# First half's scaled exponentials and inverse guesses in the free halves of the transposing PSUM banks, two channel tiles interleaved on VectorE

## What was changed

- FIRST's scaled exponentials `ea` and its inverse guess are written to the half of the turn bank that the transposes don't use, and its scaled products `kva` to acc[3]; products and scans of denominator and numerator get places of their own, so that channel tile c's product and scan can run between tile c-1's refinement and numerator on VectorE.
- The dequantisation of weight block 0 moves from VectorE to ScalarE and GpSimd, the low part of the first low-rank columns from VectorE to GpSimd.
- alpha and beta come from ScalarE; the two parameter transfers become one, issued by ScalarE. The order of SyncE's transfers and of GpSimd's and ScalarE's early jobs changes.
- TensorE waits for the refinement (`ref_done`) and no longer for the denominator before it transposes into a turn bank again, it makes weight block 3 after all of FIRST's scans, and SECOND's channel tile 3 is transposed at hidden tile 3 instead of 2.

```
+        def ea_of(js, c):
+            return ea[:] if js == ALL else turn[c % 2][:, other_half(js)]
+        def v_of(js, c):
+            return vin[:, c % 2, c // 2 * HALF:c // 2 * HALF + HALF] if js == FIRST else vin[:, c % 2, columns(js)]
+        def kva_of(js, c):
+            return acc[3][:, den_columns(js, c)] if js == FIRST else kva[:, columns(js)]
...
# SyncE, order of transfers
             for j in FIRST:
                 load_mix(0, j)
-            sp.dma_start(par[:, 0, :], decay).then_inc(par_in, 16)
-            sp.dma_start(par[:, 1, :], first).then_inc(par_in, 16)
-            load_weights(0)
             sp.dma_start(rows_raw, lora_rows).then_inc(lora_in, 16)
             load_v(0, FIRST, 0)
-            load_cols(0)
             for j in SECOND:
                 load_mix(0, j)
+            load_cols(0)
+            load_weights(0)
+            load_v(0, FIRST, 1)
+            load_v(0, FIRST, 2)
             load_weights(1)
-            load_v(0, FIRST, 1)
+            load_v(0, FIRST, 3)
+            for c in range(2):
+                load_half(0, FIRST, c)
             load_weights(2)
-            for c in range(KT):
+            for c in range(2, KT):
                 load_half(0, FIRST, c)
...
# GpSimd
+            ln1(1, SECOND)
+            cols_low_first()
+            pool.wait_ge(cols_first, 1)
+            weight_scale(0)
             weight_scale(1)
             wkv(0, FIRST, 0)
+            residual(0, FIRST, 0)
             weight_scale(2)
-            residual(0, FIRST, 0)
             wkv(0, FIRST, 1)
-            ln1(1, SECOND)
-            weight_scale(3)
             residual(0, FIRST, 1)
             wkv(0, FIRST, 2)
             residual(0, FIRST, 2)
             wkv(0, FIRST, 3)
             residual(0, FIRST, 3)
+            weight_scale(3)
+            ln2(0, FIRST)
             weight_scale(4)
-            ln2(0, FIRST)
             weight_scale(5)
...
# VectorE
             stats1(0, FIRST, [mix[:, j, :] for j in FIRST], FIRST)
-            dequantise(0)
             split_rows()
             stats1(1, SECOND, [mix[:, j, :] for j in SECOND], SECOND)
-            dve.wait_ge(par_done, 2)
-            for c in range(KT):
-                denominator(0, FIRST, c)
-                finish(0, FIRST, c)
-                if c == 0:
-                    cols_lo(0)
+            product(0, FIRST, 0)
+            dve.wait_ge(omega_done, 1)
+            past_sums(0, FIRST, 0)
+            full_sums(0, FIRST, 0)
+            sums(0, FIRST, 0)
+            for c in range(1, KT):
+                product(0, FIRST, c)
+                refine_half(0, FIRST, c - 1)
+                past_sums(0, FIRST, c)
+                refine_rest(0, FIRST, c - 1)
+                numerator(0, FIRST, c - 1)
+                full_sums(0, FIRST, c)
+                sums(0, FIRST, c)
+            refine(0, FIRST, KT - 1)
+            numerator(0, FIRST, KT - 1)
...
# TensorE
             turn_e(FIRST, 0)
             turn_e(FIRST, 1)
-            pe.wait_ge(den_done, 1)
+            pe.wait_ge(ref_done, 2)
             turn_e(FIRST, 2)
             pe.wait_ge(rows_done, 2)
             weights(0)
+            pe.wait_ge(ref_done, 4)
+            turn_e(FIRST, 3)
             turn_x1_first(0)
-            pe.wait_ge(den_done, 2)
-            turn_e(FIRST, 3)
             weights(1)
             turn_x1_first(1)
             weights(2)
             turn_x1_first(2)
-            weights(3)
             turn_x1_first(3)
             pe.wait_ge(e_done, JT)
-            pe.wait_ge(den_done, KT)
+            pe.wait_ge(ref_done, 2 * KT)
             turn_e(SECOND, 0)
             turn_e(SECOND, 1)
+            pe.wait_ge(pasta_done, 3 * KT)
+            weights(3)
...
-                if i in (1, 2):
-                    pe.wait_ge(den_done, KT + i)
-                    turn_e(SECOND, i + 1)
+                if i in (1, 3):
+                    pe.wait_ge(ref_done, 2 * (KT + i // 2 + 1))
+                    turn_e(SECOND, i // 2 + 2)
```

More of the change, by code:

```diff
@@ L75, in h_columns, with other_half, kv_columns, past_columns @@
     return columns(js)
+def other_half(js):
+    return columns(SECOND if js == FIRST else FIRST)
+def kv_columns(js, c):
+    return den_columns(js, c) if js == FIRST else columns(js)
+def past_columns(js, of_v):
+    return other_half(js) if js == FIRST and of_v else columns(js)
 def is_down(n):
@@ L108, in downs_before_hidden, with build @@
     return HT * u + max(i - 2, 0)
-def build(nc, x, x_t, ctx_t, decay, first, q_up, q_dn, w_scales, b_up, b_dn, lora_rows, lora_cols, scratch, out):
+def build(nc, x, x_t, ctx_t, params, q_up, q_dn, w_scales, b_up, b_dn, lora_rows, lora_cols, scratch, out):
     xt = x.rearrange("(n j p) d -> n j p d", p=P, j=JT)
@@ L246, in build @@
         bc_in = sem("bc_in")
+        v_first = [sem(f"v_first{c}") for c in range(KT)]
         v_in = [sem(f"v_in{s}") for s in range(2)]
@@ L255, in build @@
         par_step = sem("par_step")
-        par_done = sem("par_done")
+        omega_done = sem("omega_done")
+        relu_par = sem("relu_par")
+        alpha_done = sem("alpha_done")
+        beta_done = sem("beta_done")
         rows_hi = sem("rows_hi")
@@ L261, in build @@
         cols_done = sem("cols_done")
-        deq_done = sem("deq_done")
+        cols_first = sem("cols_first")
         centred = sem("centred")
@@ L372, in load_v @@
             def load_v(u, js, c):
-                if not (js == FIRST and c < 2):
+                if js != FIRST:
                     sp.wait_ge(kv_done, KT * u + c - 1)
                 cols = columns(js)
-                sp.dma_start(vin[:, c % 2, cols], vt[pair_of(u, js), c, :, cols]).then_inc(v_in[c % 2], 16)
+                sp.dma_start(v_of(js, c), vt[pair_of(u, js), c, :, cols]).then_inc(v_sem(js, c), 16)
             def store(p, par, c):
@@ L564, in hidden_lo, with cols_low_first @@
                                         ALU.subtract).then_inc(hlo_done, 1)
+            def cols_low_first():
+                pool.wait_ge(ln1_done, 2)
+                pool.wait_ge(cols_hi, 1)
+                low = cols[LO:DN, 0, :]
+                nc.gpsimd.tensor_tensor(low, cols_raw[LO:DN, 0, :], low.bitcast(F32),
+                                        ALU.subtract).then_inc(cols_first, 1)
             def weight_scale(n):
@@ L570, in weight_scale @@
                 pool.wait_ge(scale_in[i % 4], 16 * (i // 4 + 1))
-                pool.wait_ge(centred, n - BY_DVE + 1)
+                pool.wait_ge(centred, n + 1)
                 nc.gpsimd.tensor_tensor(raw, raw, scale.broadcast_to([P, D // BLOCK, BLOCK]),
                                         ALU.mult).then_inc(scaled, 1)
-            pool.wait_ge(par_in, 32)
+            pool.wait_ge(par_in, 16)
             pool.wait_ge(const_set, 3)
             nc.gpsimd.tensor_tensor(expo[:, 0, :], base[:], par[:, 0, :], ALU.pow).then_inc(par_step, 1)
+            pool.wait_ge(par_step, 1)
+            nc.gpsimd.tensor_scalar(expo[:, 0, :], expo[:, 0, :], -1.0, None, ALU.mult).then_inc(par_step, 1)
             ln1(0, FIRST)
[L581 to L588, removed]
+            pool.wait_ge(par_step, 2)
+            nc.gpsimd.tensor_tensor(omega[:], base[:], expo[:, 0, :], ALU.pow).then_inc(omega_done, 1)
+            ln1(1, SECOND)
+            cols_low_first()
+            pool.wait_ge(cols_first, 1)
+            weight_scale(0)
             weight_scale(1)
             wkv(0, FIRST, 0)
+            residual(0, FIRST, 0)
             weight_scale(2)
-            residual(0, FIRST, 0)
             wkv(0, FIRST, 1)
-            ln1(1, SECOND)
-            weight_scale(3)
             residual(0, FIRST, 1)
@@ L712, in exp_scaled @@
                     act.wait_ge(et_done, KT * u + c + 1)
-                if js != FIRST or c >= 1:
+                if js == ALL:
                     act.wait_ge(pastb_done, 3 * (KT * u + c))
-                nc.scalar.activation(ea[:, cols], turn[c % 2][:, cols], ACT.Copy, scale=alpha[:, c:c + 1]).then_inc(ea_done, 1)
+                nc.scalar.activation(ea_of(js, c), turn[c % 2][:, cols], ACT.Copy,
+                                     scale=alpha[:, c:c + 1]).then_inc(ea_done, 1)
             def kv_scaled(u, js, c):
-                cols = columns(js)
                 act.wait_ge(kv_done, KT * u + c + 1)
-                if js != FIRST or c >= 1:
+                if js != FIRST:
                     act.wait_ge(pasta_done, 3 * (KT * u + c))
-                nc.scalar.activation(kva[:, cols], kv[:, cols], ACT.Copy,
+                elif c >= 2:
+                    act.wait_ge(pasta_done, 3 * (c - 1))
+                nc.scalar.activation(kva_of(js, c), kv[:, kv_columns(js, c)], ACT.Copy,
                                      scale=alpha[:, c:c + 1]).then_inc(kva_done, 1)
@@ L729, in seed @@
                 if js != ALL:
-                    place = mix[:, js[0]:js[-1] + 1, c * P:(c + 1) * P]
```

(86 more changed lines are left out.)

19 lines of the change are left out of this document (5 added, 14 removed).

## The computation

```
past_b[t] = omega * past_b[t-1] + alpha * exp(k[t-1])          # a scan
past_a[t] = omega * past_a[t-1] + alpha * exp(k[t-1]) * v[t-1] # a scan
y[t] = (past_a[t] + beta * exp(k[t]) * v[t]) / (past_b[t] + beta * exp(k[t]))
x = x + y
x = x + relu(layernorm(x) @ (W_up + A_up B_up) + b_up) @ (W_down + A_dn B_dn) + b_down
```

## Baseline

| | value |
|---|---|
| time, median of 3 (lowest, highest) | 810.88 us (810.38, 811.1) |
| the profiled execution's own time | 811.27 us |
| its span | 809.5 us |
| TensorE busy | 764.6 us (94%) |
| VectorE busy | 546.9 us (68%) |
| ScalarE busy | 334.8 us (41%) |
| GpSimd busy | 328.5 us (41%) |

### Profiler output for the unedited kernel

How to read it: one execution, slowest core, us unless ns; L and a number is a source line. 1 busy time by engine, 2 the same in 40 slices (tenths; PEclk the granted TensorE clock), 3 DMA queues, 4 the chain that set the end, 5 groups by cost and what they waited for, 6 DMA issues and landing times.

```text
span 809.5 us, 10866 instructions
## 1 busy us (share of the span) xinstructions
PE 764.6 (94%) x3708; PEld 634.3 (78%) x3708; DVE 546.9 (68%) x734; ACT 334.8 (41%) x588; POOL 328.5 (41%) x297
## 2 busy tenths in 40 slices
PE   1488889899999999999999999999999999999998
PEld 1487888898888888888888888888888888888886
DVE  6778589869974799459874798559965798530001
ACT  4577664544333442434333433443343433432121
POOL 4659644427332454217432453216422544211221
PEclk9999999999999999999999999999999999999999
DMA  7264432034100530042100430052101400010001
GB/s 227 80 201 141 121 87 71 27 97 139 53 0 6 177 104 0 0 146 87 52 0 25 156 104 0 0 174 74 37 0 45 150 13 0 0 53 0 1 2 52
DMA packets 34606, 54.68 MB, mean 68 GB/s; under 512 B 8112, under 2 KB 10160, under 8 KB 34576
## 3 DMA queue, kind: packets, MB, share of 16 engines
q1 hardware_dynamic: 34576, 54.32, 21.3%
HBM read 45.89 MB, written 8.42 MB: 67 GB/s over the span
## 4 chain that ended last, share of the span: by engine, by line
PE 83%; DVE 7%; ACT 3%; POOL 3%; issue 3%; DMA 0%; SPq 0%; DVEq 0%; POOLq 0%; ACTq 0%
PE y L1420 14%; PE y L1419 13%; PE acc L1437 13%; PE y L1417 13%; PE acc L1436 13%; PE acc L1435 13%; DVE past L1018 2%; POOL wq_dn L572 1%; PE acc L1359 1%; DVE den L1040 1%; DVE den L1063 1%; DMA x_odd<-in_lora_rows 0%; POOL x_even L546 0%; DVE den L1061 0%; DVE kv L1031 0%
## 5 line engine op out<-in xcount | busy, mean ns | idle before, releaser
L563 POOL TENSOR_TENSOR h_lo<-relu,h_hi 128x512 fp32r<-128x512 f32 (+1 forms) x137 | 177.9, 1299 | 368.5 <-ACT relu L790 350.1
L784 ACT ACTIVATE h_hi<-y,bias_up 128x512 fp32r<-128x512 f32 (+1 forms) x144 | 92.3, 641 | 321.1 <-PE y L1420 320.5
L1417 PE MATMUL y<-n_hi,up_hi 128*128 128x512 f32 (+1 forms) x576 | 213.2, 370 | 3.2 <-ACT relu L790 3.1
L1420 PE MATMUL y<-n_hi,up_lo 128*128 128x512 f32 (+1 forms) x576 | 215.1, 373 | 0.0
L1419 PE MATMUL y<-n_lo,up_hi 128*128 128x512 f32 (+1 forms) x576 | 213.4, 370 | 0.0
L1437 PE MATMUL acc<-h_lo,dn_hi 128*128 128x512 f32 (+1 forms) x576 | 213.2, 370 | 0.0
L1436 PE MATMUL acc<-h_hi,dn_lo 128*128 128x512 f32 (+1 forms) x576 | 212.7, 369 | 0.0
L1435 PE MATMUL acc<-h_hi,dn_hi 128*128 128x512 f32 (+1 forms) x576 | 212.1, 368 | 0.0
L1417 PEld LDWEIGHTS y<-n_hi,up_hi 128*128 128x128 f32 x576 | 108.8, 189 | 24.3 <-ACT relu L790 4.1
L1419 PEld LDWEIGHTS y<-n_lo,up_hi 128*128 128x128 f32 x576 | 108.8, 189 | 21.8
L1436 PEld LDWEIGHTS acc<-h_hi,dn_lo 128*128 128x128 f32 x576 | 108.3, 188 | 21.0
(11 more groups left out here) (140 smaller groups left out, 733.3 us busy)
## 6 DMA issues: line engine op xcount, KB each, us to landing
vin<-in_ctx_t SPq DMA_DIRECT2D x28, 256.0 KB, 5.0
mix<-in_x_t SPq DMA_DIRECT2D x24, 256.0 KB, 3.2
wq_up<-in_q_up SPq DMA_DIRECT2D x16, 256.0 KB, 2.9
wq_dn<-in_q_dn SPq DMA_DIRECT2D x16, 256.0 KB, 3.2
x_odd<-in_x_t SPq DMA_DIRECT2D x16, 256.0 KB, 3.4
out<-x_even SPq DMA_DIRECT2D x16, 256.0 KB, 5.5
out<-x_odd SPq DMA_DIRECT2D x16, 256.0 KB, 5.5
bc<-scratch SPq DMA_DIRECT2D x6, 512.0 KB, 4.2
```

What stands on the lines that cost most here:

```text
L563: nc.gpsimd.tensor_tensor(h_lo[s][:, part], relu[:, relu_columns(js, i)], h_hi[s][:, part].bitcast(F32), ALU.subtract).then_inc(hlo_done, 1)
L784: nc.scalar.activation(h_hi[s][:, part], y1[i % 2][:, cols], ACT.Relu, bias=bias_up[:, i:i + 1]).then_inc(hhi_done, 1)
L1417: nc.tensor.matmul(y1[i % 2][:, cols], up_hi[:, k, cut], n_hi[:, k, cols], start=(k == 0), stop=False)
L1420: last = nc.tensor.matmul(y1[i % 2][:, cols], up_lo[:, k, cut], n_hi[:, k, cols], start=False, stop=(k == KT - 1))
```

## Expected

A serial start, mainly VectorE's first-half channel tiles, was taken to set the end, not TensorE. Savings of 1.6, 0.68 and 1.7 us gave 4.0 us at the last numerator, 3.9 us overall: 807.0 us, range 804.8 to 809.3.

## Measured

The changed kernel takes 803.62 us, median of four executions (802.82 to 804.28), beside 810.99 us for the kernel before (810.38 to 812.14).

A forecast was written before the change was run, and what follows sets the result against it.

The forecast's parts named there:

- nothing is counted there: VectorE's first-half numerators, 1.15 us against 0.48: read as contention with GpSimd, which gets more to do, so no saving was counted.
- The gaps: VectorE idle 2.64 us between 10 and 30 us; interleaving two channel tiles was to save 1.7 us of it.
- The start: Low-rank rows' transfer issued four issues earlier and dequantisation off VectorE: 1.6 us saved before exponentials and their transposes bind.
- The columns' split: Split of the first low-rank columns moves from VectorE to GpSimd, saving 0.68 us on VectorE's path.
- The late weight block: Weight block 3 comes behind all scans; ScalarE's second norm queues behind its eviction, an estimated 0.2 us lost.
- What follows should shift as a whole: Work after the last numerator waits on earlier blocks and moves earlier together, minus small change: 3.9 us.

## Looking back

### Why the prediction was wrong

The direction was right and the size was not: 803.62 us measured, 807.0 forecast, with 804.8 as the lowest. A 3.9 us gain was forecast and 7.4 came.

**The main cause.** VectorE reads the scaled exponentials and inverse guesses of the first pair of sequences, and the scaled products of its first half, from PSUM, and so its scans and refinements don't collide with GpSimd in the new order of work. With the changed kernel in every respect but these places, which were put into SBUF, the time was 809.06 us, a ratio of 0.9969 in place of 0.9907: about 5.0 of the 7.5 us. In that kernel the first half's four channel tiles took 17.49 us in place of 13.55, and the low part of the hidden layer's first tile began 3.98 us later. The instructions that lengthen are those with two sources in SBUF while GpSimd works: 0.41 us of a refinement became 1.27, a scan of 0.68 became 1.52. With GpSimd's early weight scaling and column split cut to an eighth in that SBUF kernel they fell back to 0.43 and 0.68 us. The Trainium skill's page "GPSIMD Engine Reference" says the same in its section "Specifications": the SBUF interfaces are shared with VectorE, with contention for VectorE instructions with two SBUF inputs. The traces agree, by those numbers. It also gives GpSimd no access to PSUM, which no run here tests.

**The step that failed first: "nothing is counted there".** The prediction read the numerators of 1.15 us against 0.48 as contention with GpSimd, and then counted nothing because GpSimd has more to do. The reading was right. Before the change three of the first half's four numerators began 0.29 us after a scaling of GpSimd's, while scans and refinements missed GpSimd's work and were short:

```profile
13.01 0.69 DVE L1018 TENSOR_TENSOR_SCAN past<-omega,kva 128x255 f32<-128x255 f32 x1
...
14.27 0.42 DVE L1063 SCALAR_TENSOR_TENSOR den<-den,mix 128x256 f32<-128x256 f32 x1
```

```profile
14.44 1.16 POOL L572 TENSOR_TENSOR wq_up<-wq_up,scales 128x512 f32<-128x512 f32 x1 [3.02 <-ACT wq_up L661]
```

The numerator that follows at 14.73 took 1.15 us. The new order moves GpSimd's work: it now falls beside other instructions of VectorE, where it meets scans and refinements with one source in PSUM. After the change three of the four numerators took 0.48 us and one 0.65, and all scans and refinements stayed short: 2.13 us less in the tiles where nothing was counted, 1.84 of it in the numerators. These have both sources in SBUF before and after, so they gained by when GpSimd works and not by the place: with everything in SBUF and the new order they took 0.47 to 0.48 us each. But there the scans and refinements paid for it, with 4.47 us more in sum (5.42 to 7.70 and 3.32 to 5.51). The places save that payment.

**The gaps were mis-sized.** The prediction took 1.7 us for interleaving, out of 2.64 idle us on VectorE as the most there was to win. But a stage can be shorter than the sum of its instructions. Instructions that don't wait for the one in front of them start about 0.08 us before it ends. The gaps of the four tiles went from +1.60 to -1.86 us in sum, 3.46 us, twice what was forecast. The Trainium skill's page "VectorE: DVE Perf Modes", in its section "The DRAIN you can't avoid", has the next instruction wait until the pipeline is empty and start earlier where it is not held. By "held" the page means a matter of start partitions, not a semaphore. The trace agrees that a start can be earlier, with a product of 0.41 us followed 0.33 us after its start. The same section says that chaining without semaphores saves nothing. Here it saves: instructions that wait for the one in front start 0.02 to 0.14 us after its end. Not all of this is interleaving: with VectorE's tiles put back one after the other but the separate places kept, the gaps summed to -0.29 us and the tiles took 15.67 us, with a time of 805.27 us. And interleaving by itself on the kernel before, in SBUF, gave only 1.1 us (810.63 us): it closed the gaps but ran refinements into GpSimd's scaling at 1.15 us each. So interleaving needs the places. The reverse is not so: with the places and without interleaving the ratio was 0.9917, beside 0.9907. With both surprises the last numerator ended 6.06 us earlier (31.03 to 24.97), where 4.0 were forecast, although the next term failed the other way.

**The start: 1.6 us earlier was forecast, and in the two profiles it is 0.2 us later.** The prediction moved the landing of the low-rank rows by the time saved in issuing it. The transfer was issued at 1.65 us, not 3.54, and landed at 7.71 us, not 7.49, as it took 6.06 us in place of 3.95. In the six profiles with the new order of transfers the same load took 4.0 to 6.1 us, mean 5.3; why it varies no run shows. In the quickest, which landed at about 5.7 us, VectorE then waited for ScalarE's scaled exponentials, as the prediction expected, and the first product started at 10.05 us. The six profiles with the new start have the first product at 10.05 to 11.42 us, mean 10.78, the two with the old one at 11.21 and 12.34. So about 1 us may be there on average, with a scatter as large; two old profiles are too few to say it.

**The columns' split** moved off VectorE for 0.68 us, as forecast.

**The late weight block** was put at 0.2 us and cost 0.95. The ScalarE rows of the changed kernel show it: the eviction waits 3.33 us for TensorE, three more jobs stand between it and the norm (`x_odd`), whose inputs were there at 30.4 us.

```profile
29.55 0.60 ACT L716 ACTIVATE dn_hi<-acc 128x512 fp32r<-128x512 f32 x1 [3.33 <-PE acc L1442]
30.04 0.62 ACT L700 ACTIVATE wq_up<-wq_up 128x512 f32<-128x512 int32 x1
30.56 0.44 ACT L754 ACTIVATE turn<-turn,alpha 128x256 f32<-128x256 f32 x1
30.92 0.62 ACT L720 ACTIVATE dn_lo<-up_lo_place 96x512 fp32r<-96x512 f32 x1
31.44 1.43 ACT L782 ACTIVATE x_odd<-acc,shift,rstd 128x512 f32<-128x512 f32 x2
```

With the products in SBUF and the block made early the stretch from the last numerator to the normed input shrank by that 0.95 us, but the products' scans met GpSimd and the time, 804.17 us, stayed.

**"What follows should shift as a whole"** missed another gain. Hidden tiles 0 to 8 took 37.17 us for 38.87. The second half's exponentials and guesses moved to PSUM too: with those alone back in SBUF this stretch took 38.12 us, and the time was 805.38 us. So 0.95 of the 1.70 us are this place's; the other 0.75 us no run separates. The prediction never looked at that half of the change; in the kernel before scans of 1.29 and 1.19 us and refinements of 1.15 us stood there.

What stays open: how the 5.0 us of the place divide between the halves (the second half alone measured 1.6 us by time, with overlapping intervals, and 0.95 us in the trace), what the places would give without the new order, and how much of interleaving's 2.1 us in the tiles reaches the end, as the ratios give 0.8 us with overlapping intervals.

### What to carry to other kernels

When VectorE and GpSimd share a stage, group VectorE's rows by instruction and look for two durations of the same shape (0.48 and 1.15 us here): the longer ones name a collision. Where one of the two sources can go into a free part of PSUM, as the scans' and refinements' could here, it is undone without taking work off either engine. Look also at the instructions that are short now: a new order moves GpSimd's work beside them, and they may need the place as much. Interleave independent chains after that, not instead of it, and price the interleaving from start-to-start distances, not from idle time. A transfer issued earlier need not land earlier by as much: here 1.9 us at the issue became a landing 0.2 us later in one profile and 1.8 us earlier in another.

### What the runs showed of the hardware that was not expected

- The collision depends on where the sources lie, not on the operation: with one source in PSUM a 128x255 scan took 0.67 to 0.69 us in all runs, beside GpSimd or not; with two in SBUF the first pair's took 0.67 to 1.55 us. GpSimd loses too: in the kernel before a scaling that takes 1.04 us alone took 1.16 with a refinement and a numerator beside it, and one that started at 45.24, just after such a scan of VectorE at 45.19, took 1.47 while the scan kept its 0.68.
- TensorE's matmuls of the first up projection start 0.21 us apart and later 0.12 us apart, while the granted clock reads 1.00, the 2.4 GHz level, in both stretches. The step came 3.1 us after the transposes ahead of it began in the changed kernel, at 6.1 us in the kernel before, and between 3.1 and 6.6 us in the other runs. That alone moves hidden tile 0 by up to about 1 us between kernels. What sets the moment, no run here shows. TensorE after the change:

```profile
35.48 0.41 PE L1487 MATMUL y<-n_hi,up_hi 128*128 128x256 f32 x1
35.69 0.41 PE L1489 MATMUL y<-n_lo,up_hi 128*128 128x256 f32 x1
...
36.12 0.30 PE L1487 MATMUL y<-n_hi,up_hi 128*128 128x256 f32 x1
36.25 0.28 PE L1489 MATMUL y<-n_lo,up_hi 128*128 128x256 f32 x1
```
